# Graph attention on 8 cores: x's parts asked for one block later, and batch 5's product behind block 7

### What is the reference?

```python
h = x @ W.T                                   # x (8192, 256), W (256, 256)
src, dst = h @ a1, h @ a2
e = leaky_relu(src[:, None] + dst[None, :], 0.2)
e = where(adj == 0, -9e15, e)                 # adj (8192, 8192) int32
h_prime = softmax(e, axis=1) @ h
return layernorm(x + h_prime)                 # eps 1e-5
```

### Which lines change?

X_HI_AT says behind which block's w_hi ScalarE makes a batch's x_hi: for batches 7 to 16 it is now the second block ahead of the batch (4k + 2) instead of the third. VectorE makes x_lo one block later too, and directly behind that block's weights, ahead of the row sums. GpSimd stands ahead of w_lo of block 4k + 2 instead of 4k + 1. Apart from these, GpSimd makes batch 5's product behind block 7, which is whole, so ahead of w_lo of block 8 instead of behind it.

```diff
-POOL_DST_AT = {2: 3, 5: 4, 8: 5, 11: 6}
+POOL_DST_AT = {2: 3, 5: 4, 7: 5, 11: 6}
...
-    X_HI_AT[first_block(_m) - (3 if _m in VEC_X_LO else 2)] = _m
-VEC_X_LO_AT = {first_block(_m) - 2: _m for _m in VEC_X_LO}
-POOL_STANDS_AT = {first_block(_m) - 3: _m for _m in VEC_X_LO}
+    X_HI_AT[first_block(_m) - 2] = _m
+VEC_X_LO_AT = {first_block(_m) - 1: _m for _m in VEC_X_LO}
+POOL_STANDS_AT = {first_block(_m) - 2: _m for _m in VEC_X_LO}
...
                 if r == 0 and b in X_DST_AT:
                     x_dst_product(dve, nc.vector, x_dst_vec, X_DST_AT[b])
+                if b in VEC_X_LO_AT:
+                    make_x_lo(dve, nc.vector, x_lo_vec, r, VEC_X_LO_AT[b])
                 for n in SUMS_AT[b]:
                     vec_sums(dve, r, n)
-                if b in VEC_X_LO_AT:
-                    make_x_lo(dve, nc.vector, x_lo_vec, r, VEC_X_LO_AT[b])
```

### Where does the old version spend its time?

The page is one execution under the profiler, slowest core; times in us unless marked ns, Lnnn a source line. Parts: engine busy times, 40 slices in busy tenths (PEclk is TensorE's granted clock), DMA queues, the critical chain, the costliest instruction groups (busy, mean ns, idle before and its releaser), DMA issues.

```text
span 218.8 us, 2699 instructions; the slowest of 8 cores (216.6 to 218.8 us)
## 1 busy us (share of the span) xinstructions
PE 206.1 (94%) x794; PEld 148.1 (68%) x794; DVE 184.2 (84%) x192; ACT 133.0 (61%) x309; POOL 162.3 (74%) x77
## 2 busy tenths in 40 slices
PE   8889999989999999999999999999999999999950
PEld 6334574665858586767887776768875887888840
DVE  0337899999979999998999998979599969993581
ACT  2236784789667639495849485759467844452370
POOL 0024896999999989798989897969597967980210
PEclk9999999999999999999999999999999999999985
DMA  4999999999999999675747895646647300000033
GB/s 100 266 351 314 333 347 334 338 347 326 308 309 348 322 342 321 222 195 184 188 120 223 247 347 207 213 151 207 178 134 219 130 1 0 0 3 0 0 103 100
DMA packets 14948, 45.85 MB, mean 210 GB/s; under 512 B 1360, under 2 KB 3920, under 8 KB 14928
## 3 DMA queue, kind: packets, MB, share of 16 engines
q1 hardware_dynamic: 14928, 45.62, 65.5%
HBM read 44.57 MB, written 1.05 MB: 208 GB/s over the span
## 4 chain that ended last, share of the span: by engine, by line
PE 56%; POOL 11%; issue 10%; DMA 7%; DVE 6%; ACT 4%; SPq 3%; DVEq 0%; ACTq 0%; POOLq 0%
PE acc L784 41%; PE acc L798 13%; DMA x_sb<-x_quads 7%; POOL w_lo L343 7%; DVE sum_ps L635 3%; POOL x_work L317 3%; ACT w_hi L527 2%; DVE w L601 2%; POOL x_lo L324 1%; ACT x_work L506 1%; PE sum_ps L832 1%; SPq L380 1%; ACT res L570 1%; SPq L388 1%; PE row_ps L832 1%
## 5 line engine op out<-in xcount | busy, mean ns | idle before, releaser
L343 POOL TENSOR_TENSOR w_lo<-w,w_hi 128x1024 fp32r<-128x1024 f32 x49 | 116.9, 2409 | 18.7 <-DVE x_lo L324 14.6
L601 DVE SCALAR_TENSOR_TENSOR w<-row_ps,node_q,adj_sb 128x1024 f32<-128x1024 f32 x63 | 80.5, 1277 | 7.4 <-PE acc L798 3.9
L635 DVE SCALAR_TENSOR_TENSOR sum_ps<-w,node_v,sum_ps 128x1024 f32<-128x1024 f32 x63 | 80.5, 1278 | 0.3
L527 ACT CAST w_hi<-w 128x1024 fp32r<-128x1024 f32 x50 | 52.2, 1044 | 42.8 <-DVE w L601 42.6
L784 PE MATMUL acc<-w_hi,x_hi 128*128 128x512 f32 x200 | 58.5, 413 | 0.0
L784 PE MATMUL acc<-w_lo,x_hi 128*128 128x512 f32 x200 | 54.1, 392 | 2.1 <-POOL w_lo L343 2.1
L784 PE MATMUL acc<-w_hi,x_lo 128*128 128x512 f32 x200 | 53.6, 389 | 0.0
L798 PE MATMUL acc<-w,x_whole 128*128 128x512 f32 x112 | 50.1, 592 | 1.1 <-DVE w L611 1.1
L784 PEld LDWEIGHTS acc<-w_hi,x_hi 128*128 128x128 f32 x200 | 37.5, 188 | 12.7 <-issue 4.8
L317 POOL TENSOR_TENSOR x_work<-x_sb,dst_vec 128x1024 f32<-128x1024 f32 (+1 forms) x15 | 35.1, 2338 | 14.5 <-DMA x_sb<-x_quads 14.5
L784 PEld LDWEIGHTS acc<-w_lo,x_hi 128*128 128x128 f32 x200 | 37.2, 188 | 11.4 <-POOL w_lo L343 3.8
(11 more groups left out here) (57 smaller groups left out, 73.1 us busy)
## 6 DMA issues: line engine op xcount, KB each, us to landing
adj_sb<-adj SPq DMA_DIRECT2D x63, 512.0 KB, 10.2
x_sb<-x_quads SPq DMA_DIRECT2D x6, 1024.0 KB, 16.6
x_sb<-x_quads SPq DMA_DIRECT2D x3, 512.0 KB, 14.6
rows_t<-x_rows_t SPq DMA_DIRECT2D x2, 512.0 KB, 7.8
res<-x_rows SPq DMA_DIRECT2D x1, 1024.0 KB, 11.8
out<-res SPq DMA_DIRECT2D x4, 256.0 KB, 2.8
x_sb<-x_quads SPq DMA_DIRECT2D x2, 256.0 KB, 6.9
adj_sb<-adj SPq DMA_DIRECT2D x2, 256.0 KB, 10.0
```

Of the source, the lines that this page charges most:

```text
L343: ops.tensor_tensor(w_lo[:, b % RING, :], w[:, b % RING, :], w_hi[:, b % RING, :].bitcast(F32), ALU.subtract).then_inc(made, 1)
L527: nc.scalar.copy(w_hi[:, b % RING, :], w[:, b % RING, :]).then_inc(hi_ready, 1)
L601: nc.vector.scalar_tensor_tensor(w[:, b % RING, :], row_ps[:, :], node_q[:, b:b + 1], adj_block(b).bitcast(U32), ALU.max, ALU.min).then_in ...
L635: made = nc.vector.scalar_tensor_tensor(sum_ps[:, :], w[:, b % RING, :], v, sum_ps[:, :], ALU.mult, ALU.add)
```

### What were the times without the change?

| | before |
|---|---|
| time, median of 3 | 221.8 us |
| profiled execution, time | 220.63 us |
| its span, slowest core (all cores) | 218.8 us (216.6 to 218.8) |
| TensorE busy | 206.1 us, 94% |
| VectorE busy | 184.2 us, 84% |
| GpSimd busy | 162.3 us, 74% |
| ScalarE busy | 133.0 us, 61% |
| x_lo on VectorE | 10 instructions, 0.948 to 3.380 us each, 14.8 us in all |
| GpSimd idle ahead of w_lo, for x_lo | 14.6 us in 10 places |

### What was predicted before the run?

TensorE was taken to set the pace, so only its waits for w_lo could be won: 221.8 - 1.1 - 0.2 = 220.5 us, plus 0.2 for new small waits, likeliest 220.7 us, range 219.8 to 221.9.

### Faster or slower?

Faster: a run takes 0.66% less time than it did.

| | before | after |
|---|---|---|
| time, median of 4 runs | 221.77 us | 220.05 us (220.01 to 220.33) |
| ratio, 95% interval | | 0.9934 (0.9913 to 0.9954) |
| profiled execution, its time | 220.63 us | 220.08 us |
| its span, slowest core | 218.8 us | 218.3 us |
| x_lo on VectorE, ten of them | 14.8 us | 15.9 us |

The profiled execution of before was 1.1 us quicker than its median, so the two spans understate the change. The start is why spans are poor yardsticks here: a core's first pass over block 0 begins anywhere from 13.0 to 15.4 us in these two profiles. The stretches behind block 15 repeat to about 0.1 us on all eight cores, so the comparison goes by them. The 0.66% itself is less firm than its interval: in the later experiments the same kernel before took 220.43 us (median of 19) instead of 221.77, and the changed kernel was not run again beside it. Why it differs is open.

A forecast was written before the change was run, and what follows sets the result against it.

The forecast's parts named there:

- TensorE bounds the kernel there: From 52 us on TensorE's passes follow with hardly a gap; only its waits for w_lo, 2.1 us in four places, can be won.
- The size of the two waits: TensorE's waits for w_lo at blocks 49 and 57: 0.56 us and about 0.55, both to go, 1.1 us removed.
- Batch 5's product: Made ahead of w_lo(8), it frees w_lo(9), for which TensorE waited 1.00 us; only some 0.2 us of gain survive.
- its limiting step: ScalarE makes w_hi(10) at 44.62 to 45.65, not hastened, so w_lo(10) begins no earlier than 45.7.
- w_lo of block 49 would be made while x_hi still waits: GpSimd makes w_lo of blocks 49 and 57 during x_hi's wait, so both TensorE waits, 1.1 us, go.
- The 0.2 us left for new small waits: w_lo of block 4k + 2 keeps about 0.3 to 2 us of slack, least behind blocks 31 and 47; 0.2 us allowed.
- The way to the other side: x_lo falls into GpSimd's w_lo(4k + 1), takes 2.43 us instead of 0.95; two batches delayed, 223.5 us; slower 0.10.

### Why was the prediction right, and where its sums were off?

In short: x_hi and x_lo are the high and the low part of x, four blocks to a batch; w_hi and w_lo are those of a block's weights. GpSimd makes w_lo, and once in each of batches 7 to 16 it stands, that is, waits for VectorE's x_lo before it goes on to the next w_lo. A parted block goes through TensorE in three passes of these parts, a whole one without them.

The main cause of the measured 0.66% is that GpSimd no longer stands for x_lo ahead of the low weights of blocks 49 and 57, and that VectorE asks for that x_lo late enough not to be held by it. With x_hi, x_lo and the stand moved for the two batches behind these blocks alone, the kernel took 219.15 us against 220.43 before (ratio 0.9928), the whole gain; with the other eight batches moved and these two left, 220.51 us (1.0003), nothing. The stand alone is not enough: with it moved for these two batches and x_hi and x_lo left where they were, the kernel took 222.77 us. x_hi and x_lo were moved only together, so which of them has to go with the stand was not tried.

- That TensorE bounds the kernel there and that only its waits for w_lo can be won: right. After the change both waits of 0.40 us are gone, the stretch from block 35 to 51 fell from 46.40 to 45.76 us and the one from there to the row sums' matmuls from 35.42 to 34.72.
- Why these two blocks. In the ring that holds x's parts of eight blocks, block 55 takes the place of 47 and block 63 that of 55, all of them parted, so x_hi of batches 14 and 16 must wait until TensorE has done block 47 or 55. Before, ScalarE sat 3.47 us ahead of x_hi at 156.28 and x_lo followed at 157.36, while GpSimd stood from 156.3 on with w_hi(49) long made (151.76 to 152.80). From the timeline of before:

```profile
151.76 1.04 ACT L527 CAST w_hi<-w 128x1024 fp32r<-128x1024 f32 x1
153.93 2.40 POOL L343 TENSOR_TENSOR w_lo<-w,w_hi 128x1024 fp32r<-128x1024 f32 x1
156.28 1.05 ACT L513 CAST x_hi<-x_work 128x1024 fp32r<-128x1024 f32 x1 [3.47 <-PE acc L784]
157.36 1.23 DVE L324 TENSOR_TENSOR x_lo<-x_work,x_hi 128x1024 fp32r<-128x1024 f32 x1 [2.23 <-ACT x_hi L513]
159.65 1.07 PE L784 MATMUL acc<-w_hi,x_lo 128*128 128x512 f32 x4
162.15 1.08 PE L784 MATMUL acc<-w_hi,x_hi 128*128 128x512 f32 x4
163.07 1.07 PE L784 MATMUL acc<-w_hi,x_lo 128*128 128x512 f32 x4
```

  In the other eight batches GpSimd stood too, 0.90 to 1.83 us each, but no wait of TensorE is listed behind it, and moving these eight alone gained nothing (220.51 us against 220.43).
- The size of the two waits was the term mis-sized: 1.1 us forecast, 1.34 measured after the change and 1.39 with the two batches alone (46.40 + 35.42 less 45.70 + 34.73). I priced a wait by the gap up to the restart, 0.56 us. In the timeline of before the last two passes of block 49 and the first two of block 50 start at 159.65, 161.12, 162.15 and 163.07: 3.42 us for three passes that take 3 x 0.907 = 2.72 us undisturbed. So a wait of 0.40 us in the list costs 0.70, of which 0.14 come behind the restart.
- Batch 5's product, moved ahead of w_lo of block 8, of which 0.2 us were forecast to survive out of the 1.0 us wait at block 9: its limiting step was right, its remainder too high. With this move alone the kernel took 220.53 us against 220.43 (1.0006). The wait at block 9 went, and one of 0.3 us came at block 10, since w_hi(10) was made no earlier; GpSimd came to w_lo(12) at the same time as before. After the change 0.16 us was left at block 12's low pass, counted from the start of block 7, but that pass began late behind its w_lo and took 1.04 us to the next, against 0.90 before. By block 15 nothing was left.
- That w_lo of block 49 would be made while x_hi still waits: not so. After the change x_hi was made at 156.79, straight behind w_hi(50), and w_lo(49) ran from about 157.3 to 159.7, with x_lo held behind it. The wait for the ring no longer showed, because w(51) and w_hi(50) were made in it.
- The 0.2 us left for new small waits, least slack being expected behind blocks 31 and 47: about 0.06 us came, up to 0.11 on other cores, and at block 50 (45.76 us from block 35 to 51 with all ten batches moved, 45.70 with two). Its w_lo was done at 163.28 and TensorE, due at 163.39, restarted with a pass of 1.13 us.
- The way to the other side, x_lo running into GpSimd's w_lo: three of the ten x_lo took 2.43 to 2.93 us after the change, the others 0.94 to 1.22. Before, two had met it already (3.38 and 2.43 us). TensorE had room for all but that 0.06 us. How near it was is shown by moving GpSimd's stand alone for the two batches: with x_lo still ahead of the next block's w, the same meeting slid VectorE's later work and the kernel took 222.77 us (1.0098).
- Range and forecast: 220.05 us lies in the range of 219.8 to 221.9 and 0.65 us under the likeliest 220.7, and the interval of the ratio reaches from 1.0 to 1.9 us of gain, so the traces' 1.34 us is the better measure of it. That the sum of gains came so near is in part luck: it was 1.1 + 0.2 - 0.2 = 1.1 us and the traces have 1.39 + 0 - 0.05, so the price of the waits, too low, and that of batch 5's product, too high, cancel in part. The rest of the 1.72 us between the medians lies in none of the stretches compared and stays open.

### What carries over to other kernels?

A wait that one engine makes on purpose (here GpSimd's for VectorE's x_lo, which its own next w_lo doesn't read) belongs ahead of work with room behind it, and where a ring forces a late producer, in a few batches only, look at those alone: two of ten carried all of it. Move the consumer's stand and the producer's place in its own queue together; the stand alone cost 1% here. Price a wait of a pipelined engine by the starts of the passes around it rather than by the idle time in the list: 0.70 us against 0.40.

### What did the runs show of the hardware?

- A meeting of VectorE's x_lo with GpSimd's w_lo is not a sharing but a turn. After the change x_lo began at 157.87, w_lo(49) ended at 159.71, and x_lo ended at 160.80, 1.09 us later; undisturbed it takes 1.22 to 1.23. The Trainium skill, "SBUF — State Buffer", section "SBUF: two separate sides", says that the port pair which the two engines share is an exclusive lock between a VectorE instruction with two inputs in SBUF and a GpSimd one that reads SBUF, and that whichever starts first holds it for the whole instruction. The trace agrees: x_lo took about its own length, counted from the end of GpSimd's instruction. It goes the other way too: with GpSimd's stand moved alone, an x_lo of 128 x 768 ran from 73.91 to 74.91 us, and the w_lo that began at 74.04 took 3.12 us instead of 2.40.
- A late pass near the end can cost more than its wait. In the kernel with GpSimd's stand moved alone for two batches, TensorE on the slowest core was busy 3.34 of the 4.00 us from 198 to 202, with a wait of 0.66; the granted clock was then 0.67 from 202 to 204 us, partly at the lower of its two levels, and 0.50 (1.2 GHz) from 204 to 206, where the kernel before had 1.00 (2.4 GHz). On six of its eight cores it fell in this way, and from the row sums' matmuls to the end of the last product these took 1.3 us or more longer than any core of before. The other two had the same wait (0.67 and 0.65 us), kept 1.00 up to 208 us and took 10.68 and 10.59 us, like the cores of before (10.45 to 10.75). What sets it off was not tried.
